# Causal attention in pairs of groups: scores of two, then values and sums of two, with four buffers of exponentials

## What was changed

TensorE runs the scores of two groups in a row and then the values and sums of two. The exponentials get a fourth buffer. On ScalarE the reciprocal of the sums and the copy of a small product move behind the exponentials of the next group. The comparison of weights, `c1`, is held in fp8 with saturation off, and the early sums of weights on ScalarE write a scratch tile instead of `c1`; some tiles lie elsewhere in SBUF.

```diff
-        e5 = region(e4, [("p_sb", [128, 3, 2, 512], BF16, 2), ("osb", [128, 512], F32, 4),
...
+        e5 = region(e4, [("p_sb", [128, 4, 2, 512], BF16, 2), ("osb", [128, 512], F32, 4),
+                         ("rec", [128, 512], F32, 4), ("c1", [128, 2, D], F8, 1), ("wqk_bf", [128, 2, 2, 8, 128], BF16, 2),
...
+        region(offset["osb"], [("junk", [128, 2, D], BF16, 2)])
...
 # TensorE (weigh_values reads p_sb[:, gg % 4, ...])
-            for gg in range(NG + LAG):
-                if gg < NG:
-                    scores(gg)
-                if gg >= LAG:
-                    weigh_values(gg - LAG)
-                    if gg - LAG in SMALL_AT:
-                        for n in SMALL_AT[gg - LAG]:
+            for g0 in range(0, NG + LAG, 2):
+                if g0 < NG:
+                    scores(g0)
+                    scores(g0 + 1)
+                if g0 >= LAG:
+                    weigh_values(g0 - LAG)
+                    weigh_values(g0 + 1 - LAG)
+                for gg in (g0 - LAG, g0 + 1 - LAG):
+                    if gg in SMALL_AT:
+                        for n in SMALL_AT[gg]:
                             small(n)
...
 # VectorE
-                E.tensor_scalar(c1[:, k % 2, :], held(u), nth[:, mat:mat + 1], None, OP.is_lt).then_inc(v_c1, 1)
+                E.tensor_scalar(c1[:, k % 2, :], held(u), nth[:, mat:mat + 1], None, OP.is_lt,
+                                saturate=False).then_inc(v_c1, 1)
...
 # ScalarE
-                if gg >= 3:
-                    E.wait_ge(t_pv, gg - 2)
-                E.activation(p_sb[:, gg % 3, :, 0:n], ps_s[gg % 2][:, :, 0:n], AF.Exp, scale=1.0).then_inc(a_exp, 1)
+                if gg >= 4:
+                    E.wait_ge(t_pv, gg - 3)
+                E.activation(p_sb[:, gg % 4, :, 0:n], ps_s[gg % 2][:, :, 0:n], AF.Exp, scale=1.0).then_inc(a_exp, 1)
...
                 E.activation(rec[:], ps_den[:], AF.Ln, scale=1.0).then_inc(a_ln, 1)
                 E.activation(osb[:], ps_o[:], AF.Identity, scale=1.0).then_inc(a_osb, 1)
+
+            def reciprocal_of_sum(quarter):
                 E.wait_ge(a_ln, quarter + 1)
                 E.activation(rec[:], rec[:], AF.Exp, scale=-1.0).then_inc(a_rec, 1)
...
-            for gg in range(NG + LAG):
+            for gg in range(NG + LAG + 1):
                 if gg < NG:
                     exp_scores(gg)
-                if gg >= LAG and last_of_quarter(gg - LAG):
+                done = gg - LAG - 1
+                if done >= 0 and last_of_quarter(done):
+                    reciprocal_of_sum(quarter_of(done))
+                if done in SMALL_AT:
+                    for n in SMALL_AT[done]:
+                        keep_small(n)
+                if LAG <= gg < NG + LAG and last_of_quarter(gg - LAG):
                     take_output(quarter_of(gg - LAG))
-                if gg >= LAG and gg - LAG in SMALL_AT:
-                    for n in SMALL_AT[gg - LAG]:
-                        keep_small(n)
```

More of the change, by code:

```diff
@@ L241, in build @@
         e4 = region(e3, [("v_sb", [128, NP, NT, 128], BF16, 2), ("k_sb", [128, 2, S], BF16, 2), ("w2", [128, 2, S + 64], BF16, 2)])
-        e5 = region(e4, [("p_sb", [128, 3, 2, 512], BF16, 2), ("osb", [128, 512], F32, 4),
-                         ("rec", [128, 512], F32, 4), ("wqk_bf", [128, 2, 2, 8, 128], BF16, 2), ("chunk", [128, 4, D], F32, 4),
-                         ("c1", [128, 2, D], BF16, 2), ("stage", [128, 4, D], F8, 1)])
+        e5 = region(e4, [("p_sb", [128, 4, 2, 512], BF16, 2), ("osb", [128, 512], F32, 4),
+                         ("rec", [128, 512], F32, 4), ("c1", [128, 2, D], F8, 1), ("wqk_bf", [128, 2, 2, 8, 128], BF16, 2),
+                         ("chunk", [128, 4, D], F32, 4), ("stage", [128, 4, D], F8, 1)])
+        region(offset["osb"], [("junk", [128, 2, D], BF16, 2)])
         region(e4, [("xn_bf", [128, 2, D], BF16, 2), ("bv_bc", [128, D], F32, 4)])
@@ L257, in build @@
         region(offset["chunk"], [("wd_sb", [128, 4, 4, D], F8, 1)])
-        region(offset["c1"], [("ob", [128, D], F32, 4)])
+        region(offset["rec"], [("ob", [128, D], F32, 4)])
         region(offset["stage"], [("gq_tm", [128, 2, D], BF16, 2)])
@@ L276, in build @@
             "wd_sb", "xr", "yb", "x1a", "x1b", "x1c", "xq_tm", "xq_fm", "gu", "g_act", "gq_tm", "gq_fm", "ob"))
-        (g_bc, b_bc, pb_bc, yb_i, gu_i, chunk_more, chunk_q) = (place[n] for n in (
-            "g_bc", "b_bc", "pb_bc", "yb_i", "gu_i", "chunk_more", "chunk_q"))
+        (g_bc, b_bc, pb_bc, yb_i, gu_i, chunk_more, chunk_q, junk) = (place[n] for n in (
+            "g_bc", "b_bc", "pb_bc", "yb_i", "gu_i", "chunk_more", "chunk_q", "junk"))
         def psum(stack, nm, shape, dt=F32):
@@ L638, in weigh_values @@
                     E.matmul(ps_o[64 * s:64 * s + 64, j:512], v_sb[:, hp, kt, 64 * s:64 * s + 64],
-                             p_sb[:, gg % 3, s, 0:n], start=first, stop=last)
+                             p_sb[:, gg % 4, s, 0:n], start=first, stop=last)
                 for s in range(2):
-                    mm = E.matmul(ps_den[64 * s:64 * s + 64, j:512], ones_bf[:], p_sb[:, gg % 3, s, 0:n],
+                    mm = E.matmul(ps_den[64 * s:64 * s + 64, j:512], ones_bf[:], p_sb[:, gg % 4, s, 0:n],
                                   start=first, stop=last)
@@ L654, in tensor_program @@
             E.wait_ge(l_j, 16)
-            for gg in range(NG + LAG):
-                if gg < NG:
-                    scores(gg)
-                if gg >= LAG:
-                    weigh_values(gg - LAG)
-                    if gg - LAG in SMALL_AT:
-                        for n in SMALL_AT[gg - LAG]:
+            for g0 in range(0, NG + LAG, 2):
[8 more added lines that the diff above has]
+                        for n in SMALL_AT[gg]:
                             small(n)
-                    if gg - LAG == FIRST_PROJ:
+                    if gg == FIRST_PROJ:
                         E.wait_ge(l_wp, 16)
@@ L1007, in sum_block @@
                     E.wait_ge(a_wu, n - 2)
-                E.activation(c1[:, n % 2, :], held(u), AF.Abs, scale=1.0, accum_out=wacc[:, mat, i:i + 1]).then_inc(a_wu, 1)
+                E.activation(junk[:, n % 2, :], held(u), AF.Abs, scale=1.0, accum_out=wacc[:, mat, i:i + 1]).then_inc(a_wu, 1)
             for t in range(NT):
```

## The program it belongs to

```python
h = layernorm(x)
q, k, v = split(h @ W_w.T + W_b)                    # 16 heads
attn = where(causal, -inf, q @ k.T / 32) + rpb[rel] # bias by distance
o = softmax(attn) @ v
x = x + layernorm(layernorm(h + o @ proj_w.T + proj_b) * ln_g + ln_b)
# feed-forward 1024 -> 4096 -> 1024, weights to -1, 0, 1 by their mean, inputs to 8 bits
g = silu(bitlinear(layernorm(x), w_gate)) * bitlinear(layernorm(x), w_up)
out = x + layernorm(bitlinear(g, w_down))
```

## The kernel as it stood

| | |
|---|---|
| median of 3 runs (lowest, highest) | 1309.17 us (1307.14, 1391.11) |
| profiled execution: its time, span of its slowest core | 1311.11 us, 1309.6 us |
| busy share of the span: TensorE, VectorE, ScalarE, GpSimd | 94%, 61%, 46%, 19% |
| 320 to 420 us: TensorE, VectorE, ScalarE busy | 99.7, 73.1, 83.0 us of 100 |
| matmuls of the chain that ended last in attention: L615, L638, L641, L620 | 8%, 7%, 4%, 4% |
| 190 to 540 us: idle of TensorE before L615, before L638 | 2.1 us, 3.9 us |

### One profiled run, no edit

One profiled execution on the slowest core, in us unless ns is written; L12 is line 12 of the kernel. 1 busy time (PEld: TensorE's weight loads), 2 busy tenths in 40 slices (PEclk: granted clock), 3 DMA queues, 4 the chain that ended last, 5 costly groups with the idle time before them and its releaser, 6 DMA issues.

```text
span 1309.6 us, 24080 instructions; the slowest of 8 cores (1303.0 to 1309.6 us)
## 1 busy us (share of the span) xinstructions
PE 1230.8 (94%) x8070; PEld 498.6 (38%) x8070; DVE 799.3 (61%) x1120; ACT 603.9 (46%) x775; POOL 246.2 (19%) x388
## 2 busy tenths in 40 slices
PE   1999999999999999989999999999999999999975
PEld 0443333333333332233444444444444444444431
DVE  3565557699776774665467556656755775566430
ACT  1363878888787887822312322333133123223320
POOL 4331010111102111301212211220222122112102
PEclk9999999999999999998999999999999999999997
DMA  9999999976888878423575656557455655655453
GB/s 200 273 299 191 299 288 339 284 243 209 225 256 228 242 253 276 139 81 73 137 170 127 152 155 150 133 140 172 137 141 137 171 133 146 155 149 133 131 151 113
DMA packets 202824, 243.15 MB, mean 186 GB/s; under 512 B 92480, under 2 KB 166336, under 8 KB 202704
## 3 DMA queue, kind: packets, MB, share of 16 engines
q1 hardware_dynamic: 196128, 222.41, 60.4%
q0 software_dynamic: 5520, 14.99, 6.5%
q10 hardware_dynamic: 1056, 4.19, 1.0%
HBM read 212.38 MB, written 16.91 MB: 175 GB/s over the span
## 4 chain that ended last, share of the span: by engine, by line
PE 86%; DMA 6%; DVE 3%; ACT 2%; issue 2%; POOL 1%; SPq 0%; POOLq 0%; DVEq 0%; ACTq 0%
PE ps_g L679 16%; PE ps_u L682 16%; PE ps_dn L694 16%; PE ps_sm L582 8%; PE ps_s L615 8%; PE ps_o L638 7%; DMA x_sb<-x 6%; PE ps_den L641 4%; PE ps_s L620 4%; PE ps_pj L650 4%; PE ps_v L566 2%; ACT gu_i L1085 0%; DMA wd_sb<-wd_q 0%; ACT p_sb L1031 0%; DVE xn_bf L734 0%
## 5 line engine op out<-in xcount | busy, mean ns | idle before, releaser
L1031 ACT ACTIVATE p_sb<-ps_s 128x1024 bf16<-128x1024 f32 (+1 forms) x320 | 279.9, 901 | 50.1 <-PE ps_s L620 39.7
L679 PE MATMUL ps_g<-wg_sb,xq_fm 128*128 128x512 fp8e4 x1024 | 243.5, 381 | 10.0 <-DMA xq_fm<-xq_tm 7.8
L694 PE MATMUL ps_dn<-wd_sb,gq_fm 128*128 128x512 fp8e4 x1024 | 238.5, 382 | 13.9 <-ACT ob L1091 12.3
L682 PE MATMUL ps_u<-wu_sb,xq_fm 128*128 128x512 fp8e4 x1024 | 242.7, 380 | 0.0
L1079 ACT ACTIVATE g_act<-ps_g,rsg 128x512 bf16<-128x512 f32 x128 | 86.8, 681 | 296.2 <-PE ps_u L682 295.9
L875 DVE TENSOR_TENSOR gu<-g_act,ps_u 128x512 f32<-128x512 bf16 x128 | 87.5, 684 | 218.8 <-ACT g_act L1079 218.3
L694 PEld LDWEIGHTS ps_dn<-wd_sb,gq_fm 128*128 128x128 bf16 x1024 | 100.1, 98 | 137.8 <-issue 19.8
L679 PEld LDWEIGHTS ps_g<-wg_sb,xq_fm 128*128 128x128 bf16 x1024 | 99.5, 98 | 134.0 <-issue 17.3
L682 PEld LDWEIGHTS ps_u<-wu_sb,xq_fm 128*128 128x128 bf16 x1024 | 100.3, 98 | 121.9 <-issue 1.6
L615 PE MATMUL ps_s<-oT,k_sb 64*64 64x512 bf16 (+3 forms) x1280 | 121.8, 369 | 5.1 <-ACT p_sb L1031 2.1
L638 PE MATMUL ps_o<-p_sb,v_sb 128*64 128x512 bf16 (+3 forms) x640 | 120.5, 373 | 4.0 <-ACT osb L1038 3.8
(11 more groups left out here) (117 smaller groups left out, 1165.7 us busy)
## 6 DMA issues: line engine op xcount, KB each, us to landing
wd_sb<-wd_q SPq DMA_DIRECT2D x128, 512.0 KB, 4.4
chunk<-wuT SPq DMA_DIRECT2D x44, 512.0 KB, 6.1
chunk<-wdT SPq DMA_DIRECT2D x40, 512.0 KB, 5.5
chunk<-wgT SPq DMA_DIRECT2D x32, 512.0 KB, 11.1
chunk_more<-wdT SPq DMA_DIRECT2D x24, 512.0 KB, 18.3
chunk_more<-wuT SPq DMA_DIRECT2D x20, 512.0 KB, 23.7
x_sb<-x SPq DMA_DIRECT2D x16, 512.0 KB, 13.4
chunk_q<-wgT SPq DMA_DIRECT2D x16, 512.0 KB, 16.1
```

The costliest lines, as they stand in the source:

```text
L679: E.matmul(ps_g[k % 2][:], xq_fm[:, t % 2, kc, :], wg_sb[:, kc, k * 512:(k + 1) * 512], start=(kc == 0), stop=(kc == 7))
L682: mm = E.matmul(ps_u[k % 2][:], xq_fm[:, t % 2, kc, :], wu_sb[:, kc, k * 512:(k + 1) * 512], start=(kc == 0), stop=(kc == 7))
L694: mm = E.matmul(ps_dn[:, fh * 512:(fh + 1) * 512], gq_fm[:, kc, :], wd_sb[:, pi % 4, kc - 4 * i, fh * 512:(fh + 1) * 512], start=(kc == 0) ...
L1031: E.activation(p_sb[:, gg % 3, :, 0:n], ps_s[gg % 2][:, :, 0:n], AF.Exp, scale=1.0).then_inc(a_exp, 1)
```

## Timing with the edit

The edit cost 1.5% of the run time.

| | before | after |
|---|---|---|
| median of 4 runs (lowest, highest) | 1309.87 us (1307.14, 1391.11) | 1329.38 us (1328.4, 1394.36) |
| ratio, 95% interval | | 1.0152 (1.0134 to 1.0170) |
| span of the profiled execution | 1309.6 us | 1327.0 us |
| first scores to first matmul of the feed-forward | 117.1 to 551.8 us | 115.6 to 568.1 us |
| behind it, to the end | 757.8 us | 758.9 us |

The change costs 1.5%, some 20 us, and nearly all of it lies in the attention, which takes 452.5 us in place of 434.7. The highest run on either side was a disturbed one; the ratio leaves such runs out.

What follows compares the result with a forecast made beforehand. TensorE was taken to set the time, ScalarE second; stops of 6.6 us per pair of heads against 1.5 to 3 saved, over seven pairs, lose 25 to 35 us, less a little: 1338 us, range 1305 to 1362.

Steps and rivals of the forecast that it cites:

- The stops at the quarter's end and after the middle product: TensorE waiting for ScalarE's chain: 1.5 us at a quarter's end (chain 4.0 against 2.55 of matmuls), about 0.8 at the middle product.
- Now stand between the two exponentials of a pair: On ScalarE, the reciprocal and small-product copy delay the second exponential, so TensorE stops; 6.6 us per pair of heads.
- The saving: On TensorE, two groups in a row halve the tile-shape changes: 0.075 us a group, 24 us at the most over 320 groups.
- The sum: Per pair of heads, stops of 6.6 us against 1.5 to 3 saved; over seven such pairs 25 to 35 us lost.
- slower by over 2%: Whole kernel: outcome slower, chance 0.50, against 0.35 for within 2% and 0.15 for faster.
- I give up half of the saving: Full groups: second scores wait for earlier exponentials, 2.06 us against 2.07 of matmuls plus the way between engines; half the saving lost.
- Some 10 us are won, 1299 us: Not-slower case: ScalarE's operations follow closer than their lengths and stops shrink to half a microsecond; chance of faster 0.15.
- something that would soften a loss: At the weights' end of attention, the predicted loss of 25 to 35 us was to be less by a little.
- The fp8 comparison and the fourth buffer: The fp8 comparison runs on VectorE, off the path; no cost was given for it.

## Looking back

### Why the prediction was right, and where it was not

The main cause of the loss is the new place of two ScalarE operations. Put back alone, with TensorE's pairs of groups kept, the kernel took 1313.3 us, ratio 1.0011 (0.9990 to 1.0032) in place of 1.0152; kept alone, with TensorE in single groups again, it took 1323.8 us, ratio 1.0085 (1.0051 to 1.0118). The copies of the small products (the queries and keys of the next pair of heads) weigh more than the reciprocal of the sums: put back alone, the copies gave 1314.9 us and the reciprocal 1323.1.

**The stops at the quarter's end and after the middle product: right.** I predicted a chain of 4.0 us, from the first scores of one pair (0.63) over an exponential, the reciprocal, a copy and another exponential to the second scores of the next, against 2.55 of matmuls, so a stop of 1.5. In the changed kernel the chain runs from 328.65 to 332.62, 3.97 us, and the scores stand 1.55 late. After the middle product I gave 0.8 (0.7 in the sum). There the trace of the changed kernel has, on TensorE and then on ScalarE:

```profile
342.38 0.41 PE L616 MATMUL ps_s<-oT,k_sb 64*64 64x512 bf16 x4
342.62 0.39 PE L621 MATMUL ps_s<-w,j_bf 64*64 64x512 bf16 x4
343.86 0.36 PE L616 MATMUL ps_s<-oT,k_sb 64*64 64x384 bf16 x4 [0.86 <-ACT p_sb L1037]
```

```profile
341.20 1.02 ACT L1037 ACTIVATE p_sb<-ps_s 128x1024 bf16<-128x1024 f32 x1 [2.34 <-PE ps_s L621]
342.12 0.68 ACT L1005 ACTIVATE k_sb<-ps_sm,wb_sb 128x512 bf16<-128x512 f32 x1
342.69 2.66 ACT L1037 ACTIVATE p_sb<-ps_s 128x1024 bf16<-128x1024 f32 x3
```

The second scores, due 0.45 after the first at 342.83, start at 343.86: 1.03 late, after a copy that took ScalarE's time between two exponentials. The lengths added up this well though ScalarE's operations overlap a little (the reciprocal ends at 330.98, the copy starts at 330.88), because the way from one engine to the other, which I left out, makes up for it: 0.16 us from the end of the first scores to the exponential, 0.15 from the last exponential to the second scores. The Trainium skill, "ScalarE: Activation LUTs" (section "What ACT_TABLE_LOAD costs"), says that operations in a row overlap by about 93 ns; this trace agrees with 0.10.

**"Now stand between the two exponentials of a pair": only partly the pairs' doing.** I charged these stops to the pairs. But in single groups the same order of ScalarE costs 11 us, against 18 in pairs: TensorE has three groups of its own there, 3.3 us, for the same chain, and is still stopped, by 0.64 us at a quarter's end. The old order ran reciprocal and copy while TensorE was at the small product and the scores behind it, and needed no new exponential; the new one puts them between two exponentials for which TensorE then waits, whatever the grouping.

**The saving: mis-sized, 24 us "at the most" against 34 measured.** I counted the two changes of tile shape, 0.07 and 0.08 us, and took 0.24 for every other step. Within a longer run of one shape the later steps take 0.21 to 0.22, so a full pair takes 1.97 us and not 2.07, and with half of the exponentials left out the scores took 392 us in pairs and 426 in single groups. The sum set 46 us of stops against 10 to 21 us of saving kept. The stops came out near: of TensorE's 51 waits for exponentials in the changed kernel, 43.2 us in all, the 35 of 0.6 us and more make 38.4. The attention grew by only 17.8 us, so at least 24 us of saving were kept (estimate: 43.2 less the 1.2 of before, less 17.8). This is the term that put the forecast at 1338 us, 9 over the 1329.4, and gave "slower by over 2%" the highest chance where the measured 1.5% lies within. The Trainium skill, "TensorEngine Tiling (Array Packing)" (section "Key Properties"), says that a change of tiling mode drains the engine; the longer step after such a change, 0.31 against 0.21 to 0.24 without, agrees.

**"I give up half of the saving" in full pairs: little is given up in the changed kernel, all of it once its long stops are gone.** In the changed kernel the 16 waits under 0.6 us make only 4.8 us. With ScalarE's order put back, full pairs alternate 2.45 and 1.97 us, 4.42 for four groups against 4.44 before. There are two score buffers, and a pair fills both, so ScalarE can run ahead of TensorE by no more than a pair and neither engine can use its slack. That is why pairs with the old order end at the time of before; with half of the exponentials left out the waits fell from 28.5 to 1.1 us. A third score buffer was not tried.

**"Some 10 us are won, 1299 us" on the other side: not reached, since the feed-forward needs more than the end of attention.** With the waits for exponentials all but gone (1.1 us, pairs with half of the exponentials left out), the last scores began at 508 us in place of 550, and the kernel still took 1313.3 us. On the slowest core the first rows of the feed-forward were ready at 549 us, 41 us after the last scores, since VectorE's chain of norms that makes them stands in its program behind 186 of the 192 blocks of feed-forward weights. VectorE was through with those at 522 us, against 500 before: from 470 to 525 us it waited 26.6 us for blocks in place of 5.1, while some 6 MB of other loads, which go out as the last pair of heads begins, went out 36 us earlier than before. No run shows that it was these loads that held the blocks up. In the kernel before the chain didn't wait for blocks: VectorE stood 16.5 us for one of those other loads, so there it followed the attention. What a shorter attention can gain thus stays open. The cores of that run ended at 1292 to 1312 us, where those of the kernel before ended at 1303 to 1310, and the time is that of the slowest. I had named the chain only as something that would soften a loss.

**The fp8 comparison and the fourth buffer: off the path, as predicted.** With both kept, TensorE's and ScalarE's orders old and half of the exponentials left out, the kernel took 1307.9 us, ratio 0.9988 (0.9973 to 1.0002). The comparison itself fell from 822 to 788 ns on VectorE. A run of these two alone with all exponentials was not made, so a cost of 2 or 3 us hidden by the shorter exponentials stays possible.

### What to carry to other kernels

Where two engines hand buffers back and forth, an extra operation belongs in the stretch in which the other engine works on something else; look up that stretch (here the small product and the scores behind it, some 2.9 us) before an operation is moved "out of the way". Grouping work by tile shape saves on the matmul engine, but a group that fills every buffer between two engines ties them to each other's pace: count the buffers first. And before you price a faster stage, look at what runs beside it and must be done when it ends, and at the loads that its end releases.

### What the runs showed of the hardware

Matmuls of one tile shape quicken after the first step behind a change of shape: in full groups the steps follow at 0.24, 0.22, 0.21 and then 0.32 us into the other shape, at a granted clock of 1.00 in that stretch. And a wait in the views of TensorE is shorter than the stop by what the matmul before reaches into it: 1.37 shown for 1.55, 0.86 for 1.03, 0.57 for 0.64.
